# Second norm's rows turned by VectorE blocks and a detour through DRAM instead of 32 TensorE transposes; the sums and low parts of these rows made later

## The chip, the cores and the metric

The kernel runs on one core of one Trainium2 chip. The metric is the device time in microseconds; three runs of the kernel before gave 847.82, 848.09 and 848.74 us, median 848.09. The profiled execution that the rows come from took 847.72 us, with a span of 846.0 us.

## The reference

A decoder layer on x of shape 8 x 128 x 512 (B x S x D), all float32:

```python
x = x + attn(layernorm(x), Wqkv, bqkv, Wo, bo)                    # one head of 128
x = x + xattn(layernorm(x), ctx, mask, position_bias, ln_weight,  # 32 heads of 128
              w_q, w_k, w_v, w_out)
x = x + ffn(layernorm(x), base_W, router_W, lora_A, lora_B)       # 8 experts, top 2
# inside xattn, with h = layernorm(x):
#   q = rmsnorm(h, ln_weight) @ w_q.T ; k = ctx @ w_k.T ; v = ctx @ w_v.T
#   softmax(q k^T + bias, masked) @ v, then @ w_out.T, added to h
```

The second norm is the one in front of `xattn`. The change touches how its rows, normalised twice (layernorm and rmsnorm), come to lie with the feature dimension on the partitions, as the query projections need them.

## The kernel before

Tokens are held as [128 partitions, 8 sequences, 512]. Weights are multiplied in three passes: each float32 operand is split into a high part (ScalarE) and a low part (VectorE), and a product is high*high, high*low, low*high.

**The projections.** A pair of heads is one projection, numbered n. Keys and values of 16 pairs of heads from the context, and the queries of 16 pairs, are made with a seven-product scheme (Strassen-Winograd): 7 slots, each 2 halves of the depth times 3 passes, so 42 matmuls of 128x512. The combined weights are made per projection: GpSimd makes four sums (`sum_weights`, L559, L561, L565, L566), ScalarE the high parts (L1143, `high`), VectorE the low parts (L1505, `low`). What comes out in PSUM is collected by ScalarE (four copies, L1151, `take`) and VectorE (three additions, L1514, `take`). All of this is prepared during projection n for n + 1 (GpSimd's sums: those for n + 1 start when all products of n - 1 are done). On ScalarE the order within a projection is: high part 0, copy 0, high 1, copy 1, high 2, copy 2, high 3, beside work (`then`), copy 3. High 1 waits for the second sum and high 2 for the fourth; the slots of TensorE from the third on wait for those copies (L779, L781).

Projections 2 to 27 (13 iterations of keys, then values) run beside the preparation of everything else. Then come V1 (28), V0 (29), K0 (30), Q0 (31), K1 (32), which are the last of the context's and the first query projection, and then 15 steps, one for each pair of heads, with scores, softmax, values and output.

**Values.** After a values projection VectorE turns the result by 32x32 blocks (L1608, four instructions) into `turned`, and SyncE stores this in DRAM in four transfers with pieces of 128 B (L368). VectorE may not write `turned` again before the store has landed (`v_stored`). From V1 on, there is such a turn in three projections that follow one another (`turn(V1 - 1)`, `turn(V1)`, `turn(V0)`), while before it is every second one.

**The second norm.** ScalarE makes the rows in projections 9 and 10 (L1084). TensorE turns them with 16 transposes before projection 10 and 16 before 12 (L693), ScalarE takes them from PSUM and scales them with ln_weight in 11 and 12 (L1077). These `x_raw` tiles have seven slots: four are loaded, three come from sums of VectorE (`x_sum`, L1660, 4 instructions of 128x1024 with two inputs in SBUF). High parts are 7 copies of ScalarE (L1131), low parts 7 subtractions of VectorE (`x_lows`, L1665, 128x1024, also two inputs in SBUF). They must be ready for Q0. VectorE's `beside` table says after which projection's own work each is done: the residual (`add_normalised`, L1427) after 10 and 12, sums 0 and 1 after 14, the mask (L1675) and then sums 2 and 3 after 16, low parts in twos after 18, 20 and 24, one low part and the mask's reduction (L1678) after 22. GpSimd adds mask and bias (L582) after its sums for 18 and for 20.

**Queues.** SyncE issues all transfers in an order written out by hand (`ahead(k)`, `fetch_heads`): for each k the store of the values (four), the fetch of the next value weights (two), the store of the keys (one), the fetch of the next key weights (two). Each fetch waits until the last low part has been made from the buffer it overwrites.

Of the kernel before, what the change touches and what calls it, by code (L numbers as in the profile page):

```python
# [6 lines left out]
ACT = mybir.ActivationFunctionType  # L7
# [4 lines left out]
P = 128  # L12
B = 8
C = 512
# [51 lines left out]
def decoder_kernel(nc, x, ctx_t, mask, w_qkv, b_qkv, w_o, b_o, ln_w, pos_bias, weights, w_base, w_routed, w_lora_b,  # L66
                   out):
    with ExitStack() as ctx:
# [7 lines left out]
        def put(name, at, shape, dt=F32):  # L76
            return nc.alloc_sbuf_tensor_at(name, shape, dt, offset=at)
# [7 lines left out]
        def sem(name):  # L85
            return ctx.enter_context(nc.semaphore(name))
# [22 lines left out]
        rows = put("rows", rows_at, [P, B, C])  # L109


        xt = [put("xt_hi", x_at, [P, KC, T], F32R), put("xt_lo", x_at + 16 * KB, [P, KC, T], F32R)]
        wq = [put("wq_hi", x_at + 32 * KB, [P, KC * 3 * P + C], F32R),
              put("wq_lo", x_at + 40 * KB, [P, KC * 3 * P + C], F32R)]
# [72 lines left out]
        values = nc.dram_tensor("values", [GROUPS, QUAD, PAIR * B, 4, 4, QUAD], F32).ap()  # L187


        by_blocks = nc.dram_tensor("by_blocks", [PAIR, 4, QUAD, 4, B * QUAD], F32).ap()  # L190

        bank = [ctx.enter_context(nc.psum_tensor(f"bank{i}", [P, BANK], F32)) for i in range(8)]
# [54 lines left out]
        ctx_made = sem("ctx_made")  # L247
        ctx_hi_ready = sem("ctx_hi_ready")
        ctx_lo_ready = sem("ctx_lo_ready")
        x_rows_copied = sem("x_rows_copied")  # L250
        x_made = sem("x_made")
        x_hi_ready = sem("x_hi_ready")
# [65 lines left out]
        def _(sp):  # L318
# [70 lines left out]
            sp.wait_ge(rows_t_done, 4 * KC)  # L389
            sp.dma_start(mask_raw[:, :, :], mask).then_inc(mask_loaded, 16)  # L390
            sp.dma_start(bias[:, :, :], pos_bias[0]).then_inc(bias_loaded, 16)
            with sp.Fori(7, GROUPS - 4) as k:
                ahead(k)
                fetch_heads(0, k + 4, K_COLS)
            ahead(GROUPS - 4)
# [118 lines left out]
        def _(pool):  # L514
# [36 lines left out]
            def sum_weights(p, m, free=None):  # L551


                if free is not None:
                    pool.wait_ge(product_done, free[0])
                pool.wait_ge(raw_loaded[p], 32 * (m + 1))
                a11, a12, a21, a22 = (raw[p][:, n, :] for n in range(4))
                s = w_sum[p]
                pool.tensor_tensor(s[:, 1, :], a21, a22, ALU.add).then_inc(w_made[p], 1)  # L559
                pool.wait_ge(w_made[p], 4 * m + 1)  # L560
                pool.tensor_tensor(s[:, 2, :], s[:, 1, :], a11, ALU.subtract).then_inc(w_made[p], 1)  # L561
                if free is not None:
# [36 lines left out]
            pool.tensor_tensor(wq[1][:, OUT_COLS], raw_a[:, OUT_COLS], wq[0][:, OUT_COLS].bitcast(F32),  # L599
                               ALU.subtract).then_inc(w_o_lo_ready, 1)  # L600
            sum_weights(1, 0)
            for n in range(2, 22):
                sum_for(n)
                if n == 10:
                    root(1, half(0), spans(1, 0))
                    root(1, half(1), spans(1, 1))
                if n == 18:
                    pool.wait_ge(mask_ready, 1)
                    add_mask(0, 0)
                if n == 20:  # L610
                    add_mask(0, 1)
            with pool.Fori(11, GROUPS - 2) as k:
                sum_weights(0, k, (SLOTS * (2 * k - 1),) * 2)
                sum_weights(1, k, (SLOTS * 2 * k,) * 2)
            for n in (V1, V0, K0, Q0, K1):
                sum_for(n)

# [51 lines left out]
        def _(pe):  # L669
# [8 lines left out]
                return ins  # L678

            def turn_rows(layer, i):  # L680
                if i == 0 and layer:
                    pe.wait_ge(out_added, B)
                pe.wait_ge(rows_ready, spans(layer, i))
                if layer == 0:
                    pe.wait_ge(rows_ready_v, 1)
                for c in range(KC):
                    if i:
                        if layer == 1:
                            pe.wait_ge(x_rows_copied, c + 1)
                        else:  # L690
                            pe.wait_ge(xt_lo_ready, c + 1)
# [97 lines left out]
            def project_ctx(n, slots=range(SLOTS), **kw):  # L789
                project(n, n % 2, n // 2, OF_CTX, slots, odd=n % 2 == 1, **kw)  # L790
# [96 lines left out]
            for n in (V1, V0, K0):  # L887
# [177 lines left out]
        def _(act):  # L1065
# [60 lines left out]
            def x_high(slot):  # L1126
                loaded, made = (0, 3, 5), {1: 1, 4: 3, 2: 3, 6: 4}
                act.wait_ge(x_rows_copied, 2 * KC)
                if slot not in loaded:
                    act.wait_ge(x_made, made[slot])  # L1130
                act.copy(tok[OF_X][0][:, slot, :, :], tok_raw[OF_X][:, slot, :, :]).then_inc(x_hi_ready, 1)  # L1131
# [98 lines left out]
            def rows_high(i):  # L1230
# [8 lines left out]
            for k in range(1, 10):  # L1239
                keys_taken(k, beside.get(2 * k))  # L1240
                values_taken(k, beside.get(2 * k + 1))
            with act.Fori(10, GROUPS - 2) as k:
                keys_taken(k)
                values_taken(k)

            def take_last(n, of, odd=False, prepare=True):

# [93 lines left out]

            def split_last_rows(p):
                for m in range(2):
                    act.wait_ge(rows_t_done, 4 * KC + 2 * p + m + 1)
# [32 lines left out]
        def _(dve):  # L1377
# [284 lines left out]
            def x_lows(*some):  # L1662
                for slot in some:
                    dve.wait_ge(x_hi_ready, HIGH_X.index(slot) + 1)
                    dve.tensor_tensor(tok[OF_X][1][:, slot, :, :], tok_raw[OF_X][:, slot, :, :],  # L1665
                                      tok[OF_X][0][:, slot, :, :].bitcast(F32), ALU.subtract).then_inc(x_lo_ready, 1)

            def both_spreads():
                spreads(1, half(0))
                spreads(1, half(1))  # L1670

            def masks(i):
# [4 lines left out]
                else:  # L1677
# [9 lines left out]
            for k in range(1, 13):  # L1687
                for n, taken in ((2 * k, keys_taken), (2 * k + 1, values_taken)):
                    taken(k)
                    if n in beside:  # L1690
                        beside[n]()
                    elif n == 8:
                        own_stats(6, 7)
                        both_spreads()
                    elif n == 16:
                        masks(0)
                        x_sum(2, 3)
                    elif n == 22:
                        x_lows(4)
                        masks(1)  # L1700
            with dve.Fori(13, GROUPS - 2) as k:
                keys_taken(k)
                values_taken(k)
# [249 lines left out]
```

## Time and profile before

| what | value |
|---|---|
| median of 3 runs | 848.09 us (847.82 to 848.74) |
| profiled execution | 847.72 us, span 846.0 us |
| TensorE matmul, busy | 830.9 us, 98% |
| VectorE busy | 642.1 us, 76% |
| ScalarE busy | 414.6 us, 49% |
| GpSimd busy | 363.0 us, 43% |
| DMA | 139.80 MB, mean 165 GB/s |

In the rows PE is TensorE, DVE VectorE, ACT ScalarE, POOL GpSimd, and SPq SyncE's queue of transfers. L followed by a number is a line of the kernel. `<-` leads from an output to its inputs, and in brackets stands how long the engine had been idle before and what released it. A matmul's own duration (390 ns) overlaps with the next one's: the pace is read from the distance of starts.

### The profile page before, as it was taken

How to read it: one execution, taken by the hardware profiler on the slowest of the kernel's cores; microseconds unless marked ns; L12 is line 12 of the kernel's file. 1: busy time of each engine (PE TensorE's matmuls, PEld its weight loads, DVE VectorE, ACT ScalarE, POOL GpSimd, SP SyncE). 2: the span in 40 equal slices, each digit the busy share in tenths (PEclk: the TensorE clock that was granted, in tenths of full speed). 3: DMA queues.
4: the chain of work that ended last, by engine and by line, in shares of the span. 5: the costliest groups of instructions: out<-in, count | busy, mean ns of one | idle time of the engine just before them, and what ended most of it. 6: DMA issues, size and time to landing. Idle time of an engine off the chain costs nothing.

```text
span 846.0 us, 14168 instructions
## 1 busy us (share of the span) xinstructions
PE 830.9 (98%) x4336; PEld 705.7 (83%) x4336; DVE 642.1 (76%) x1118; ACT 414.6 (49%) x1073; POOL 363.0 (43%) x333
## 2 busy tenths in 40 slices
PE   5999999999999999999999999999999999999998
PEld 4788888888778888888888888888888888888897
DVE  6988877788887777578867877678667866786774
ACT  3834455664544444365545654455435553555230
POOL 2413434333553323264565565644564455534200
PEclk9999999999999999999999999999999999999999
DMA  8026577667666667828867675766667675764002
GB/s 297 15 100 172 151 162 171 153 162 162 155 176 184 155 149 141 190 82 246 230 194 221 199 204 177 208 190 188 193 191 207 187 192 183 222 189 111 1 14 87
DMA packets 232611, 139.80 MB, mean 165 GB/s; under 512 B 139776, under 2 KB 206976, under 8 KB 230784
## 3 DMA queue, kind: packets, MB, share of 16 engines
q1 hardware_dynamic: 232576, 139.38, 60.6%
q8 instruction: 16, 0.26, 0.1%
q14 instruction: 19, 0.16, 0.1%
HBM read 90.07 MB, written 49.28 MB: 165 GB/s over the span
## 4 chain that ended last, share of the span: by engine, by line
PE 91%; DVE 3%; DMA 2%; ACT 1%; POOL 1%; SPq 1%; issue 0%; DVEq 0%; POOLq 0%
PE bank L675 76%; PE bank L730 7%; PE bank L821 7%; DMA values<-turned 1%; SPq L368 1%; DVE turned L1608 1%; PE bank L693 0%; DMA acc<-in_x 0%; PE bank L978 0%; DVE xt_lo L1436 0%; ACT w_hi L1143 0%; POOL w_sum L559 0%; POOL w_sum L561 0%; DVE ctx_raw L1526 0%; DVE rows L1415 0%
## 5 line engine op out<-in xcount | busy, mean ns | idle before, releaser
L1151 ACT COPY st<-bank 128x512 f32<-128x512 f32 x192 | 112.6, 587 | 227.2 <-PE bank L675 226.2
L675 PE MATMUL bank<-ctx_hi,w_hi 128*128 128x512 f32 x448 | 176.8, 395 | 1.1 <-ACT st L1151 0.5
L1514 DVE TENSOR_TENSOR st<-bank,st 128x512 f32<-128x512 f32 x144 | 99.5, 691 | 101.1 <-PE bank L675 96.5
L675 PE MATMUL bank<-ctx_hi,w_lo 128*128 128x512 f32 x448 | 174.5, 390 | 0.0
L675 PE MATMUL bank<-ctx_lo,w_hi 128*128 128x512 f32 x448 | 174.5, 390 | 0.0
L559 POOL TENSOR_TENSOR w_sum<-raw 128x256 f32<-128x256 f32 x48 | 40.5, 843 | 223.0 <-PE bank L675 195.4
L627 POOL TENSOR_TENSOR weighed<-probs,row_scale 128x512 f32<-128x512 f32 x60 | 66.1, 1108 | 121.9 <-DVE row_scale L1466 121.4
L675 PEld LDWEIGHTS bank<-ctx_hi,w_hi 128*128 128x128 f32 x448 | 84.1, 188 | 23.4 <-ACT st L1151 4.4
L675 PEld LDWEIGHTS bank<-ctx_hi,w_lo 128*128 128x128 f32 x448 | 84.1, 188 | 17.7
L675 PEld LDWEIGHTS bank<-ctx_lo,w_hi 128*128 128x128 f32 x448 | 84.1, 188 | 16.7
L1092 ACT ACTIVATE probs<-probs,neg_max 128x128 f32<-128x128 f32 x248 | 96.2, 393 | 0.1
L675 PE MATMUL bank<-wo_hi,ot_hi 128*128 128x512 f32 x240 | 95.0, 396 | 0.0
L675 PE MATMUL bank<-wo_hi,ot_lo 128*128 128x512 f32 x240 | 93.6, 390 | 0.0
L675 PE MATMUL bank<-wo_lo,ot_hi 128*128 128x512 f32 x240 | 93.4, 389 | 0.0
L1381 DVE TENSOR_TENSOR acc<-bank,acc 128x512 f32<-128x512 f32 x136 | 89.7, 681 | 4.7 <-PE bank L675 4.7
L1505 DVE TENSOR_TENSOR w_lo<-w_sum,w_hi 128x512 fp32r<-128x512 f32 x96 | 83.1, 866 | 10.8 <-POOL w_sum L565 7.6
L675 PE MATMUL bank<-x_hi,w_hi 128*128 128x512 f32 x224 | 89.1, 398 | 0.0
L675 PE MATMUL bank<-x_hi,w_lo 128*128 128x512 f32 x224 | 87.4, 390 | 0.0
L675 PE MATMUL bank<-x_lo,w_hi 128*128 128x512 f32 x224 | 87.1, 389 | 0.0
L582 POOL TENSOR_TENSOR bias_mask<-mask_add,bias 128x1024 f32<-128x1024 f32 x32 | 77.2, 2433 | 9.0 <-DVE first_probs L1445 9.0
L1103 ACT CAST ot_hi<-bank 128x512 fp32r<-128x512 f32 x66 | 38.5, 586 | 68.4 <-PE bank L821 66.5
L1505 DVE TENSOR_TENSOR w_lo<-raw,w_hi 128x256 fp32r<-128x256 f32 x96 | 67.0, 697 | 3.9 <-ACT w_hi L1143 3.9
(165 smaller groups left out, 1529.8 us busy)
## 6 DMA issues: line engine op xcount, KB each, us to landing
raw<-in_weights SPq DMA_DIRECT2D x128, 256.0 KB, 3.5
values<-turned SPq DMA_DIRECT2D x64, 256.0 KB, 4.4
v<-values SPq DMA_DIRECT2D x64, 256.0 KB, 4.9
by_blocks<-probs SPq DMA_DIRECT2D x30, 512.0 KB, 3.4
probs_t<-by_blocks SPq DMA_DIRECT2D x120, 128.0 KB, 2.8
keys<-st SPq DMA_DIRECT2D x14, 1024.0 KB, 4.9
st<-keys SPq DMA_DIRECT2D x28, 512.0 KB, 5.3
acc<-in_x SPq DMA_DIRECT2D x8, 256.0 KB, 6.4
```

The lines of the kernel that those rows point to most:

```text
L559: pool.tensor_tensor(s[:, 1, :], a21, a22, ALU.add).then_inc(w_made[p], 1)
L582: pool.tensor_tensor(bias_mask[j][:, :, :], mask_add[:, :, :], bias[:, j, :].unsqueeze(1).to_broadcast([P, B, P]), ALU.add).then_inc(bias_ ...
L627: pool.tensor_tensor(weighed[i][:, :, :], of[j][:, half(i), :], row_scale[:, j, half(i)].unsqueeze(2).to_broadcast([P, HALF, P]), ALU.mult ...
L675: ins = pe.matmul(out_ap, lhs[a], rhs[b], start=start and k == 0, stop=stop and k == n - 1, skip_group_check=again)
L730: ins = pe.matmul(banks[i][:, cols(t)], q(HALF * i + t), k(HALF * i + t), start=True, stop=True)
L821: ins = pe.matmul(banks[i][:, cols(t)], v[:, j, b, :], probs_t[j][:, :, b, :], start=True, stop=True)
L1092: ins = act.activation(of[:, b, :], of[:, b, :], ACT.Exp, bias=neg_max[:, j, b:b + 1], accum_out=sums[:, j, b:b + 1])
L1103: act.copy(to(i), banks[i][:, :]).then_inc(ot_hi_ready, 1)
L1151: act.copy(to[:, i, j, :], (y, other, y, y)[which][:, :]).then_inc(act_took, 1)
L1381: dve.tensor_tensor(acc[:, b, :], of[:, :], acc[:, b, :], ALU.add).then_inc(out_added, 1)
L1505: dve.tensor_tensor(w[p][1][:, at, :], of, w[p][0][:, at, :].bitcast(F32), ALU.subtract).then_inc(w_lo_ready[p], 1)
L1514: dve.tensor_tensor(to[:, i, j, :], (other, y, other)[which][:, :], to[:, i, j, :], ALU.add).then_inc(dve_took, 1)
```

## The change

- TensorE no longer turns the rows: 32 transposes and their waits go. The projections 2 to 27 become one loop on TensorE; those of ScalarE, VectorE and GpSimd are all written out (their loops covered the last iterations before).
- VectorE turns the rows by 32x32 blocks: 4 instructions of 128x512 after projection 10 and 4 after 12 (`turn_x`).
- SyncE stores the blocks in DRAM (2 x 4 transfers of 256 KB with pieces of 128 B, at k = 5 and 6) and loads them back (2 x 4 transfers of 256 KB with pieces of 2 KB, at k = 7 and 8) into `x_turned`, which lies where the rows lay.
- ScalarE takes the rows from SBUF in projections 19 and 20 instead of 11 and 12. All that follows is later: high parts in 21 to 27; residual after 14 and 16; sums 0 and 1 after 22; sums 2 and 3, then the mask after 24; the mask's reduction and then three low parts after 26; one low part after 27, two after V1, one after V0. GpSimd's mask additions are after the sums for 26 and 27. Mask and bias are loaded at k = 10.

The core of the diff:

```diff
@@ SyncE
-            for k in range(1, 7):
+            def store_x(i):
+                sp.wait_ge(x_blocks_turned, HALF * (i + 1))
+                for a in range(4):
+                    sp.dma_start(x_by_blocks[i, :, :, :, a, :].rearrange("j c b k -> j (c b) k"),
+                                 x_blocks[i][cols(a, QUAD), :, :, :].rearrange("j c b k -> j (c b) k")
+                                 ).then_inc(x_blocks_stored[i], 16)
+            def load_x(i):
+                sp.wait_ge(x_blocks_turned, B)
+                sp.wait_ge(x_blocks_stored[i], 16 * 4)
+                for d in range(4):
+                    sp.dma_start(x_turned[cols(d, QUAD), :, cols(i, BANK)],
+                                 x_by_blocks[i].rearrange("j (c d) b a k -> j c d (b a k)", c=KC)[:, :, d, :]
+                                 ).then_inc(x_turned_loaded[i], 16)
+            for k in range(1, 11):
                 ahead(k)
                 fetch_heads(0, k + 4, K_COLS)
+                if k == 5:
+                    store_x(0)
+                if k == 6:
+                    store_x(1)
+                if k == 7:
+                    load_x(0)
+                if k == 8:
+                    load_x(1)
+                if k == 10:
+                    load_mask()
@@ GpSimd
-            for n in range(2, 22):
+            for n in range(2, 28):
                 sum_for(n)
...
-                if n == 18:
+                if n == 26:
                     pool.wait_ge(mask_ready, 1)
                     add_mask(0, 0)
-                if n == 20:
+                if n == 27:
                     add_mask(0, 1)
@@ TensorE
-            for n in range(2, 14):
-                if n == 10:
-                    turn_rows(1, 0)
-                if n == 12:
-                    turn_rows(1, 1)
-                project_ctx(n)
-            with pe.Fori(7, GROUPS - 2) as k:
+            with pe.Fori(1, GROUPS - 2) as k:
                 project(2 * k, 0, k, OF_CTX)
                 project(2 * k + 1, 1, k, OF_CTX, odd=True)
@@ ScalarE
+                act.wait_ge(x_turned_loaded[i], 16 * 4)
                 for c in range(KC):
-                    act.wait_ge(rows_t_done, 2 * KC + KC * i + c + 1)
                     slot = ((0, 5), (6, 3))[i][c // 2]
-                    act.activation(tok_raw[OF_X][:, slot, c % 2, :], ROWS_T[1][c][:, :], ACT.Copy,
+                    act.activation(tok_raw[OF_X][:, slot, c % 2, :], x_turned[:, c, cols(i, BANK)], ACT.Copy,
                                    scale=ln_w_cols[:, c:c + 1]).then_inc(x_rows_copied, 1)
...
-            beside = {9: lambda: rows_high(0), 10: lambda: rows_high(1), 11: lambda: take_rows(0),
-                      12: lambda: take_rows(1), 13: lambda: x_highs(0, 3), 14: lambda: x_highs(5),
-                      15: lambda: x_highs(1), 17: lambda: x_highs(4), 18: lambda: x_highs(2), 19: lambda: x_highs(6)}
+            beside = {9: lambda: rows_high(0), 10: lambda: rows_high(1), 19: lambda: take_rows(0),
+                      20: lambda: take_rows(1), 21: lambda: x_highs(0, 3), 22: lambda: x_highs(5),
+                      23: lambda: x_highs(1), 25: lambda: x_highs(4), 26: lambda: x_highs(2), 27: lambda: x_highs(6)}
@@ VectorE
+            def turn_x(i):
+                dve.wait_ge(rows_ready, spans(1, i))
+                for b in range(HALF * i, HALF * (i + 1)):
+                    dve.transpose(x_blocks[i][:, :, b - HALF * i, :],
+                                  rows[:, b, :].rearrange("p (c j) -> p c j", j=QUAD)).then_inc(x_blocks_turned, 1)
-                      10: lambda: add_normalised(0), 12: lambda: add_normalised(1), 14: lambda: x_sum(0, 1),
-                      18: lambda: x_lows(0, 3), 20: lambda: x_lows(5, 1), 24: lambda: x_lows(2, 6)}
+                      10: lambda: turn_x(0), 12: lambda: turn_x(1), 14: lambda: add_normalised(0),
+                      16: lambda: add_normalised(1), 22: lambda: x_sum(0, 1), 27: lambda: x_lows(1)}
-                    elif n == 16:
-                        masks(0)
-                        x_sum(2, 3)
-                    elif n == 22:
-                        x_lows(4)
-                        masks(1)
+                    elif n == 24:
+                        x_sum(2, 3)
+                        masks(0)
+                    elif n == 26:
+                        masks(1)
+                        x_lows(0, 3, 5)
             turn(V1 - 1, GROUPS - 3, 1)
             takes(V1, 0, 1, V0 // 2)
+            x_lows(4, 2)
             turn(V1, GROUPS - 2, 0)
             takes(V0, 1, 0, K0 // 2, odd=True)
+            x_lows(6)
             turn(V0, GROUPS - 1, 1)
```

## Rows read from the trace of the kernel before

**Rows 1.** The page: busy time of TensorE, and the chain that ended last, by engine
```profile
PE 830.9 (98%) x4336; PEld 705.7 (83%) x4336; DVE 642.1 (76%) x1118; ACT 414.6 (49%) x1073; POOL 363.0 (43%) x333
...
PE 91%; DVE 3%; DMA 2%; ACT 1%; POOL 1%; SPq 1%; issue 0%; DVEq 0%; POOLq 0%
```

**Rows 2.** The chain in order of time (start us, us, what)
```profile
52.06 40.83 PE bank L675 x180
...
140.86 1.75 PE bank L693 x16
...
161.67 1.75 PE bank L693 x16
```

**Rows 3.** TensorE's timeline at projection 10's start, in 17, in 25 and in K0
```profile
142.68 0.40 PE L675 MATMUL bank<-ctx_lo,w_hi 128*128 128x512 f32 x1
...
215.15 0.39 PE L675 MATMUL bank<-ctx_hi,w_lo 128*128 128x512 f32 x1
216.02 0.50 PE L675 MATMUL bank<-ctx_hi,w_hi 128*128 128x512 f32 x1 [0.48 <-ACT st L1151]
...
293.59 0.50 PE L675 MATMUL bank<-ctx_hi,w_hi 128*128 128x512 f32 x1
293.93 0.39 PE L675 MATMUL bank<-ctx_lo,w_hi 128*128 128x512 f32 x1
...
344.01 0.39 PE L675 MATMUL bank<-ctx_hi,w_lo 128*128 128x512 f32 x1
344.79 0.47 PE L675 MATMUL bank<-ctx_hi,w_hi 128*128 128x512 f32 x1 [0.39 <-DVE st L1514]
```

**Rows 4.** Timelines of VectorE, GpSimd and ScalarE in projection 25 (start 289.68)
```profile
288.90 2.90 DVE L1665 TENSOR_TENSOR x_lo<-x_raw,x_hi 128x1024 fp32r<-128x1024 f32 x2
...
290.79 1.60 POOL L561 TENSOR_TENSOR w_sum<-w_sum,raw 128x256 f32<-128x256 f32 x1
...
292.43 0.62 ACT L1143 CAST w_hi<-w_sum 128x512 fp32r<-128x512 f32 x1 [0.83 <-POOL w_sum L561]
```

**Rows 5.** The same in projections 17 (start 211.52) and 23 (start 270.64)
```profile
211.34 2.89 DVE L1660 TENSOR_TENSOR x_raw<-x_raw 128x1024 f32<-128x1024 f32 x2
...
211.54 1.61 POOL L559 TENSOR_TENSOR w_sum<-raw 128x256 f32<-128x256 f32 x1 [6.20 <-PE bank L675]
...
270.99 1.21 DVE L1678 TENSOR_REDUCE has_key<-mask_raw 128x8 f32<-128x1024 uint8 x1
...
271.75 0.73 POOL L561 TENSOR_TENSOR w_sum<-w_sum,raw 128x256 f32<-128x256 f32 x1
```

**Rows 6.** VectorE's block transposes, by line (duration ns min/median/max)
```profile
L1477 DVE STREAM_TRANSPOSE probs<-weighed x60: 664/684/715, 366.1 to 758.7; 128x512 f32<-128x512 f32 x60
```

**Rows 7.** Timelines of VectorE and SyncE's queue, from V1 to K0
```profile
318.04 2.49 DVE L1608 STREAM_TRANSPOSE turned<-st 128x512 f32<-128x512 f32 x4
...
320.55 4.45 SPq L368 DMA_DIRECT2D values<-turned  x4
...
326.76 0.69 DVE L1514 TENSOR_TENSOR st<-bank,st 128x512 f32<-128x512 f32 x1
...
328.50 2.49 DVE L1608 STREAM_TRANSPOSE turned<-st 128x512 f32<-128x512 f32 x4 [1.05 <-DMA values<-turned]
...
331.02 6.33 SPq L368 DMA_DIRECT2D values<-turned  x4
...
340.64 2.49 DVE L1608 STREAM_TRANSPOSE turned<-st 128x512 f32<-128x512 f32 x4 [3.67 <-DMA values<-turned]
```

**Rows 8.** SyncE's queue in projections 11 to 13
```profile
160.30 1.80 SPq L328 DMA_DIRECT2D raw<-in_weights  x2
163.66 4.57 SPq L368 DMA_DIRECT2D values<-turned  x4
171.59 1.27 SPq L333 DMA_DIRECT2D raw<-in_weights  x2
```

**Rows 9.** ScalarE's taking of the rows, and GpSimd's waits from 60 to 345 us
```profile
L1077 ACT ACTIVATE x_raw<-bank,ln_w_cols x8: 685/694/708, 157.5 to 170.3; 128x512 f32<-128x512 f32 x8
...
POOL w_sum L559 <- PE bank L675: 175.4, 29, 12.4
```

More of the change, by code:

```diff
@@ L109, in decoder_kernel @@
         rows = put("rows", rows_at, [P, B, C])
+        x_blocks = [put(f"x_blocks{i}", x_at + 8 * KB * i, [P, C // QUAD, HALF, QUAD]) for i in range(2)]
+        x_turned = put("x_turned", rows_at, [P, KC, T])
         xt = [put("xt_hi", x_at, [P, KC, T], F32R), put("xt_lo", x_at + 16 * KB, [P, KC, T], F32R)]
@@ L187, in decoder_kernel @@
         values = nc.dram_tensor("values", [GROUPS, QUAD, PAIR * B, 4, 4, QUAD], F32).ap()
+        x_by_blocks = nc.dram_tensor("x_by_blocks", [2, QUAD, C // QUAD, HALF, 4, QUAD], F32).ap()
         by_blocks = nc.dram_tensor("by_blocks", [PAIR, 4, QUAD, 4, B * QUAD], F32).ap()
@@ L249, in decoder_kernel @@
         ctx_lo_ready = sem("ctx_lo_ready")
+        x_blocks_turned = sem("x_blocks_turned")
+        x_blocks_stored = [sem(f"x_blocks_stored{i}") for i in range(2)]
+        x_turned_loaded = [sem(f"x_turned_loaded{i}") for i in range(2)]
         x_rows_copied = sem("x_rows_copied")
@@ L384, in _, with load_mask @@
             fetch_heads(0, 4, K_COLS)
-            for k in range(1, 7):
+            def store_x(i):
[11 more added lines that the diff above has]
+                                 ).then_inc(x_turned_loaded[i], 16)
+            def load_mask():
+                sp.wait_ge(x_rows_copied, 2 * KC)
+                sp.dma_start(mask_raw[:, :, :], mask).then_inc(mask_loaded, 16)
+                sp.dma_start(bias[:, :, :], pos_bias[0]).then_inc(bias_loaded, 16)
+            for k in range(1, 11):
                 ahead(k)
                 fetch_heads(0, k + 4, K_COLS)
[L389 to L392, printed above, removed]
+                if k == 5:
[8 more added lines that the diff above has]
+                    load_mask()
+            with sp.Fori(11, GROUPS - 4) as k:
                 ahead(k)
@@ L606, in _ @@
                     root(1, half(1), spans(1, 1))
-                if n == 18:
+                if n == 26:
                     pool.wait_ge(mask_ready, 1)
                     add_mask(0, 0)
-                if n == 20:
+                if n == 27:
                     add_mask(0, 1)
-            with pool.Fori(11, GROUPS - 2) as k:
-                sum_weights(0, k, (SLOTS * (2 * k - 1),) * 2)
-                sum_weights(1, k, (SLOTS * 2 * k,) * 2)
             for n in (V1, V0, K0, Q0, K1):
@@ L680, in turn_rows @@
             def turn_rows(layer, i):
-                if i == 0 and layer:
-                    pe.wait_ge(out_added, B)
                 pe.wait_ge(rows_ready, spans(layer, i))
-                if layer == 0:
-                    pe.wait_ge(rows_ready_v, 1)
+                pe.wait_ge(rows_ready_v, 1)
                 for c in range(KC):
                     if i:
[L688 to L691, printed above, removed]
+                        pe.wait_ge(xt_lo_ready, c + 1)
                     for t in range(HALF):
@@ L1128, in x_high @@
                 act.wait_ge(x_rows_copied, 2 * KC)
+                if slot == 0:
+                    for i in range(2):
+                        act.wait_ge(x_blocks_stored[i], 16 * 4)
                 if slot not in loaded:
@@ L1234, in rows_high @@
                 normalise(1, i, range(HALF * i, HALF * (i + 1)))
-            beside = {9: lambda: rows_high(0), 10: lambda: rows_high(1), 11: lambda: take_rows(0),
-                      12: lambda: take_rows(1), 13: lambda: x_highs(0, 3), 14: lambda: x_highs(5),
-                      15: lambda: x_highs(1), 17: lambda: x_highs(4), 18: lambda: x_highs(2), 19: lambda: x_highs(6)}
-            for k in range(1, 10):
+            beside = {9: lambda: rows_high(0), 10: lambda: rows_high(1), 19: lambda: take_rows(0),
+                      20: lambda: take_rows(1), 21: lambda: x_highs(0, 3), 22: lambda: x_highs(5),
+                      23: lambda: x_highs(1), 25: lambda: x_highs(4), 26: lambda: x_highs(2), 27: lambda: x_highs(6)}
+            for k in range(1, GROUPS - 2):
                 keys_taken(k, beside.get(2 * k))
                 values_taken(k, beside.get(2 * k + 1))
-            with act.Fori(10, GROUPS - 2) as k:
-                keys_taken(k)
-                values_taken(k)
             def take_last(n, of, odd=False, prepare=True):
@@ L1343, in split_last_rows @@
                 for m in range(2):
-                    act.wait_ge(rows_t_done, 4 * KC + 2 * p + m + 1)
+                    act.wait_ge(rows_t_done, 2 * KC + 2 * p + m + 1)
                     act.activation(xt[0][:, 2 * m:2 * m + 2, cols(p, 2 * P)],
@@ L1684, in _ @@
                       5: lambda: add_b_o(7), 6: lambda: own_stats(0, 1, 2, 3, 4), 7: lambda: own_stats(5),
-                      10: lambda: add_normalised(0), 12: lambda: add_normalised(1), 14: lambda: x_sum(0, 1),
-                      18: lambda: x_lows(0, 3), 20: lambda: x_lows(5, 1), 24: lambda: x_lows(2, 6)}
-            for k in range(1, 13):
+                      10: lambda: turn_x(0), 12: lambda: turn_x(1), 14: lambda: add_normalised(0),
+                      16: lambda: add_normalised(1), 22: lambda: x_sum(0, 1), 27: lambda: x_lows(1)}
+            for k in range(1, GROUPS - 2):
                 for n, taken in ((2 * k, keys_taken), (2 * k + 1, values_taken)):
@@ L1694, in _ @@
                         both_spreads()
-                    elif n == 16:
+                    elif n == 24:
+                        x_sum(2, 3)
                         masks(0)
-                        x_sum(2, 3)
-                    elif n == 22:
-                        x_lows(4)
+                    elif n == 26:
                         masks(1)
-            with dve.Fori(13, GROUPS - 2) as k:
-                keys_taken(k)
-                values_taken(k)
+                        x_lows(0, 3, 5)
             turn(V1 - 1, GROUPS - 3, 1)
             takes(V1, 0, 1, V0 // 2)
+            x_lows(4, 2)
             turn(V1, GROUPS - 2, 0)
             takes(V0, 1, 0, K0 // 2, odd=True)
+            x_lows(6)
             turn(V0, GROUPS - 1, 1)
```

## The prediction, made before the changed kernel was run

> **What bounds the kernel now.** I read the page first: TensorE is busy 98% of the span, and the chain that ended last runs 91% through it [rows 1]. So only two things can move the time: TensorE's own work, and the short stalls between its matmuls. The chain in order of time gives the pace: 180 matmuls in 40.83 us, 226.8 ns each, with no stall [rows 2]. A projection of 42 is then 9.52 us. TensorE's timeline gives the stalls. From projection 10's start (142.68) to slot 5's wait in K0 (344.79) lie 202.11 us [rows 3]. In it are 20 projections and 29 matmuls more, 869 in all, 197.0 us, and the second sixteen transposes, 1.75 us [rows 2]. What is left, 3.36 us, is stall.
>
> Where it lies shows in the same timeline. In projection 17 the step before slot 3 is 0.87 us instead of 0.23 (215.15 to 216.02), with the small steps after it 1.08 us in all. In 25 the two steps at slot 3 and the two at slot 4 are late by 0.39 us together, and 15, 19 and 21 repeat this (0.43, 0.53, 0.38). In K0 slot 5 is late by 0.55 [rows 3]. 23 has none.
>
> These stalls have one cause. In projection 25 VectorE makes two low parts of x from 288.90 to 291.79; GpSimd's second sum, 0.73 us where VectorE makes a reduction beside it [rows 5], takes 1.60 us; ScalarE's high part 1 waits for it until 292.43, the copy behind it on the same engine is late, and TensorE's slot 3 waits for this copy [rows 4]. In 17 the mask came first on VectorE, so the two sums of x ended later and hit two of GpSimd's sums in full (1.61 us each) [rows 5]. K0 is another case: VectorE's turn waited 3.67 us for the store of the turn before, and the take behind it reached TensorE late [rows 7, 3].
>
> The Trainium skill (SBUF — State Buffer, "SBUF: two separate sides" and "Who interferes with whom") says the same as a mechanism: a VectorE instruction with two inputs in SBUF and a GpSimd instruction that reads SBUF exclude each other for a whole instruction, while a reduction, or one with a single input outside the two-port modes, does not. The trace agrees (1.60 against 0.73 us). It speaks against bunching low parts, as this change does, and for block transposes, which have one input.
>
> **The change part by part.**
>
> *The 32 transposes go.* Two groups of 16 at 1.75 us each [rows 2], on the path in full: -3.50 us. The next late thing, the preparation of weights, did not stall TensorE in 10 to 14, so all of this is gained.
> The Trainium skill (TensorE: Matmul & The Clock Gate, "Part 4: PE-mode transpose") gives about 275 ns for one transpose in a kernel; 32 times this would be a gain of 8.8 us. The row's pace is 1.75/16 = 109 ns; the measurement decides.
>
> *The eight block transposes on VectorE.* The nearest row with permuted blocks has 684 ns each [rows 6]; four in a row take 2.49 us [rows 7]. They take the place of the residual after 10 and 12, which took longer, and single-input block transposes lie beside GpSimd's sums in every even projection without a stall of TensorE. Cost 0. If this cover were gone, at most 2 x 2.49 = 5.0 us; VectorE has some 4 us free in each odd projection, so I take 0.
>
> *The detour.* store_x(0) comes behind the fetch at 160.30+1.80 and takes as long as a store of values (4.57, at worst 6.33 us [rows 8, 7]). It pushes the store of values from 163.66 to about 166.7 (168.5), which then ends at 171.3 (174.8); the weights behind it are issued at 171.59 now. So they come 0 to 3 us later. They were issued some 8 us before GpSimd's sums want them with about 4 us to land, so nothing waits; GpSimd waits for TensorE alone from 60 to 345 us [rows 9]. `turned` is wanted 19 us after its last turn. The loads (eight of 256 KB) come at k = 7 and 8 in the same gap, two projections and more before ScalarE wants them. Cost 0; at worst, were the queue to back up by one more store, 2 x 2 us.
>
> *The taking of the rows* has the same eight instructions (0.69 us [rows 9]) at the same place in a projection, where ScalarE is idle. 0. The residual after 14 and 16 did not stall in 11 and 13. 0. TensorE's loop over 13 instead of 7 iterations: the boundaries at 14, 16 and so on show no step. 0.
>
> *The sums and low parts, before*: 0.43 + 1.08 + 0.53 + 0.38 + 0.39 = 2.81 us of stalls in 15 to 25 go.
>
> *And after*, by taking turns between VectorE and GpSimd:
> - 23 (behind two sums): 0.43, as 15 had. 25 (two sums, then the mask): now the pair comes first, so as in 15 and not as in 17: 0.40.
> - 27 (the reduction, then three low parts). The reduction takes 1.2 us and disturbs nothing [rows 5]. Low parts then run to about 5.6 us after TensorE's start of 27 and hold up three of GpSimd's four sums. The second sum ends at about 2.6, which is hardly late. The fourth ends at 5.2 (if it goes before the third low part) or 6.3 (if behind it). High part 2 and the copy behind it put slot 4 at 6.8 or 7.9 us instead of 5.5: 1.3 to 2.4 us. No row shows three in a row; bounds are 0.4 (two only) and 3.0. I take 2.0, nearer the case where the waiting VectorE goes first, as it does in 17.
> - 28 (one low part): one in front of a projection cost nothing in 23. 0 directly. But it pushes the turn of 318.04 by 1.22.
> - V1 to K0. VectorE's low parts 4 and 2 start when its work for V1 ends (326.76 + 0.69 [rows 7]) and take 2.85; the first store lands 1.2 us later (329.7) and would be waited for anyway. So the second turn starts at 330.3 instead of 328.50 [rows 7]: +1.8. Low part 6 lies within the 3.67 us in which VectorE waited: hidden. The third turn is then at 342.4 and K0's slot 5 late by 1.8 us more; the two low parts cost 29 the usual 0.4, but that is time in which the chain of turns runs on. Stalls of 29 and K0 together: 0.55 + 0.11 before, 2.46 after, +1.8. Bounds: 0.6 (if the second store issues in 4.45 us instead of 6.33, which would take 1.9 off, not all of it to be had), and 5.7 (nothing hidden, four low parts of 1.43).
>
> After: 0.43 + 0.40 + 2.0 = 2.83, and +1.8 in the tail. Sum: -3.50 - 2.81 + 2.83 + 1.8 = -1.7 us. The profiled execution of 847.72 becomes 846.0; it lay 0.37 under the median of the runs, so for the median 848.09 - 1.7 = 846.4. I put it at 846.3.
>
> **The rivals.**
>
> *A, the low parts hardly collide.* If GpSimd gets its turns (27 costs 0.4, the tail 1.2 or less): -3.50 - 2.81 + 1.2 + 1.2 = -3.9, 844.2 us. For it: GpSimd does get in between two low parts. Against it: three in a row leave no pause before 5 us.
>
> *B, slower: the chain of turns from 27 to K0 carries all the low parts.* If the waits of VectorE there hide nothing, because each delay also pushes the store behind it and the queue, the four low parts in it cost 4 x 1.43 = 5.7 instead of 1.8, and 27 costs 3.0: -6.31 + 0.83 + 3.0 + 5.7 = +3.2, 851.3 us. It decides from 3.5 us more than I count. For it: VectorE waits 1.05 us only before the second turn. Against: 3.67 us of wait before the third.
>
> *C, the detour backs up the queue.* A MB of 128 B pieces more, twice, back to back with the values' own: if weights or keys land late, TensorE stalls in 12 to 15 by up to 4 us: 850.3; if by 1 to 2, 847.5, no change. For it: a store of values took 6.33 us instead of 4.45 once. Against: margins of 4 us and more.
>
> *D, a small gain eaten up*: 27 costs 3.0 and the tail 2.5 instead of 2.0 and 1.8: no change, 848.0.
>
> That the rows still hold up something else (the block detour not off the path) would show as a wait of ScalarE in 19; there are 2 projections between, and I give it nothing of its own.
>
> **How the numbers follow.** Main case 55% (845.4 to 847.2), A 18%, D 12%, C 8%, B 7%. A difference of 0.2%, 1.7 us, is about what can be told from no change; the border to faster is at 846.4, inside the main case. Half of the main case and all of A: faster 0.46. The other half, D and part of C: same 0.40. B and the rest of C: slower 0.14. The range from A's 844.2 into D and C: 844.2 to 849.0.
>
> **What would show it.** No L693 between 100 and 300 us; TensorE's distance from the start of 9 to that of 13 is 4 x 9.52 = 38.1 us instead of 41.6. Projections 15, 17, 19 and 21 without steps; 23 and 25 about 0.4 each; 27 about 2 us, at slot 4, with GpSimd's sums of 1.6 us or more beside L1665; K0 late at slot 5 by 2 us or more behind the turn. Wrong if 27 is under 0.5 us, if the tail adds under 0.8 or over 3, or if GpSimd waits for weights in 12 to 15.

## The result and the profile after

The changed kernel takes 844.57 us (median of 6 runs, 844.05 to 845.52) against 848.06 us before (6 runs): a ratio of 0.996, 95% interval 0.995 to 0.997, so 3.5 us faster. The profiled executions took 844.8 and 847.72 us, with spans of 843.1 and 846.0. The forecast was 846.3, its range 844.2 to 849.0, its main case 845.4 to 847.2: the direction is right and the time lies in the range, but outside the main case, and the gain is twice the forecast's.

The page of the changed kernel: busy time, and the chain by engine, answering to [rows 1].

```profile
PE 827.3 (98%) x4304; PEld 703.2 (83%) x4304; DVE 646.3 (77%) x1126; ACT 415.2 (49%) x1073; POOL 362.9 (43%) x333
...
PE 93%; DVE 2%; POOL 2%; ACT 1%; issue 1%; DMA 0%; SPq 0%; DVEq 0%; POOLq 0%
```

The chain in order of time (start us, us, what), from projection 5 to 25. It answers to [rows 2]: 816 matmuls in 185.67 us are 227.5 ns each, with no transpose between them and one small stall (0.40 us in 23).

```profile
98.75 185.67 PE bank L710 x816
...
284.49 1.03 POOL w_sum L597
...
285.59 1.61 POOL w_sum L599
...
288.30 0.93 POOL w_sum L604
...
290.41 9.68 PE bank L710 x41
```

TensorE's timeline at the two largest stalls that are left, in 25 and 27. They answer to [rows 3]: the step before is 0.77 us at 290.41 and 1.96 us at 311.44, where an unstalled one is 0.23.

```profile
289.64 0.40 PE L710 MATMUL bank<-ctx_hi,w_lo 128*128 128x512 f32 x1
290.41 0.50 PE L710 MATMUL bank<-ctx_hi,w_hi 128*128 128x512 f32 x1 [0.37 <-ACT st L1178]
...
309.48 0.39 PE L710 MATMUL bank<-ctx_hi,w_lo 128*128 128x512 f32 x1
311.44 0.50 PE L710 MATMUL bank<-ctx_hi,w_hi 128*128 128x512 f32 x1 [1.58 <-ACT st L1178]
```

Every projection's length less 42 x 226.7 ns, read from the starts of TensorE's timeline, gives the whole account. All others from 2 to 30 are within 0.01 us of zero.

| projection | before | after | forecast for after |
|---|---|---|---|
| 5 | 0.38 | 0.39 | as before |
| 9 and 11 (transposes) | 3.51 | 0 | 0 |
| 15, 17, 19, 21 | 2.42 | 0 | 0 |
| 23 | 0 | 0.40 | 0.43 |
| 25 | 0.39 | 0.94 | 0.40 |
| 27 | 0 | 1.90 | 2.0 |
| 29 and K0 (30) | 0.66 | 0.61 | 2.46 |
| sum | 7.36 | 4.24 | |

The difference is 3.12 us. The first matmuls of the last query projection (759.34 and 756.43 us) and the spans lie only 2.9 apart, because this execution of the changed kernel came to projection 2 0.35 us later (64.50 against 64.15), and 0.1 us more was gained behind K0.

VectorE and GpSimd in projection 27 of the changed kernel (start 304.24), answering to [rows 4, 5]. The three low parts run into one another for 4.74 us, and the last three of GpSimd's sums take 1.60, 1.54 and 1.71 us. ScalarE's high part 2 waited 2.24 us for the fourth.

```profile
303.68 1.21 DVE L1708 TENSOR_REDUCE has_key<-mask_raw 128x8 f32<-128x1024 uint8 x1
304.93 4.74 DVE L1689 TENSOR_TENSOR x_lo<-x_raw,x_hi 128x1024 fp32r<-128x1024 f32 x3
...
305.30 1.60 POOL L599 TENSOR_TENSOR w_sum<-w_sum,raw 128x256 f32<-128x256 f32 x1
307.05 1.54 POOL L603 TENSOR_TENSOR w_sum<-raw,w_sum 128x256 f32<-128x256 f32 x1
308.55 1.71 POOL L604 TENSOR_TENSOR w_sum<-raw 128x256 f32<-128x256 f32 x1
...
310.28 0.62 ACT L1170 CAST w_hi<-w_sum 128x512 fp32r<-128x512 f32 x1 [2.24 <-POOL w_sum L604]
```

The three turns of the tail and the stores, answering to [rows 7]. The second store issues in 4.50 us instead of 6.33; its last transfer lands 7.9 us after the issue began instead of 9.6, and the third turn waits 2.07 us instead of 3.67.

```profile
316.24 2.48 DVE L1632 STREAM_TRANSPOSE turned<-st 128x512 f32<-128x512 f32 x4
...
327.45 2.48 DVE L1632 STREAM_TRANSPOSE turned<-st 128x512 f32<-128x512 f32 x4
...
329.95 4.50 SPq L378 DMA_DIRECT2D values<-turned  x4
...
337.88 2.49 DVE L1632 STREAM_TRANSPOSE turned<-st 128x512 f32<-128x512 f32 x4 [2.07 <-DMA values<-turned]
```

SyncE's queue in 12 and 13, answering to [rows 8], then the stores of values behind the two loads, and ScalarE's first high part in 14.

```profile
159.74 5.95 SPq L398 DMA_DIRECT2D x_by_blocks<-x_blocks  x4
165.73 5.89 SPq L378 DMA_DIRECT2D values<-turned  x4
171.67 2.26 SPq L343 DMA_DIRECT2D raw<-in_weights  x2
174.03 0.56 SPq L372 DMA_DIRECT2D keys<-st  x1
...
200.46 9.58 SPq L378 DMA_DIRECT2D values<-turned  x4
...
219.52 8.85 SPq L378 DMA_DIRECT2D values<-turned  x4
...
179.99 0.41 ACT L1170 CAST w_hi<-raw 128x256 fp32r<-128x256 f32 x1
```

The keys' store landed at 179.96 us, and this high part, which waits for it, started at 179.99, 0.86 us after projection 14's first matmul instead of the 0.68 of 15, 16 and 17. TensorE lost nothing by it.

### The profile page after: what moved, and what is told of

It reads as the page before. It is cut to its first block, busy times and chain, and to the rows that moved or that the text cites. A ratio compares the mean times of both kernels' runs of the same rounds, so it can differ in the third digit from the quotient of the medians.

```text
span 843.1 us, 13993 instructions
## 1 busy us (share of the span) xinstructions
PE 827.3 (98%) x4304; PEld 703.2 (83%) x4304; DVE 646.3 (77%) x1126; ACT 415.2 (49%) x1073; POOL 362.9 (43%) x333
## 4 chain that ended last, share of the span: by engine, by line
PE 93%; DVE 2%; POOL 2%; ACT 1%; issue 1%; DMA 0%; SPq 0%; DVEq 0%; POOLq 0%
PE bank L710 78%; PE bank L759 7%; PE bank L850 7%; POOL w_sum L599 1%; POOL w_sum L604 0%; DMA acc<-in_x 0%; PE bank L1001 0%; DVE xt_lo L1460 0%; POOL w_sum L597 0%; ACT w_hi L1170 0%; DVE ctx_raw L1550 0%; DVE rows L1439 0%; ACT ctx_hi L1147 0%; PE bank L777 0%; PE bank L860 0%
```

## The experiments

Ratios are to the kernel before, run on the same chip.

### Is the transposes' time gained in full? (b1_eight_transposes)

```diff
-                    for t in range(HALF):
+                    for t in range(HALF) if layer == 0 else (HALF - 1,):
                         ins = pe.transpose(ROWS_T[layer][c][:, cols(t)],
```

> The kernel before, with 8 of the 32 transposes of the second norm left (one of four in each group; three quarters of the rows are not turned, all waits stay). If the transposes lie on the path in full, at 109 ns each, 24 of them take 2.63 us away: ratio 0.9969, both groups of 16 shrink from 1.75 to 0.44 us. If the next late thing took their place (a rival: the preparation of weights is the bound beside them), under 1.5 us. It also gives another sample of K0's stall and of the second store of values in the tail: 0.55 us and 6.3 us if they belong to the order of the work, less if they were this execution's own.

844.54 against 847.88 us, ratio 0.996 (0.9946 to 0.9974). The chain of waits has both groups at 0.44 us instead of 1.75 [rows 2]:

```profile
141.47 0.44 PE bank L693 x4
...
161.00 0.44 PE bank L693 x4
```

9 to 12 lost 2.57 us of their excess (3.53 to 0.96; forecast 2.63). Nothing took its place. But the kernel was 0.67 us better still: K0's stall was gone as well, with nothing changed in the tail. (The run leaves three quarters of the rows unturned, so its output is not the layer's; its instructions otherwise stay.)

### Where did the tail's 1.8 us go? (b2_tail_lows, b3_loop_written_out)

The core of b2's change. b3 only writes VectorE's last loop out (`range(1, 14)`, the separate loop of one iteration gone): the order of the work stays, the place of the code moves.

```diff
-                      18: lambda: x_lows(0, 3), 20: lambda: x_lows(5, 1), 24: lambda: x_lows(2, 6)}
-            for k in range(1, 13):
+                      18: lambda: x_lows(0, 3), 20: lambda: x_lows(5), 27: lambda: x_lows(1)}
+            for k in range(1, 14):
...
             takes(V1, 0, 1, V0 // 2)
+            x_lows(4, 2)
...
             takes(V0, 1, 0, K0 // 2, odd=True)
+            x_lows(6)
```

> The kernel before, with four low parts of x moved to where the changed kernel has them (one after 27, two after V1, one after V0; VectorE's last loop written out). The term that failed in the forecast: by it, 29 and K0 together stall 2.5 us instead of 0.66, and 21 and 25 lose 0.77, so +1.0 us. Rival (a fetch of instructions of 16 KB held up the second store in the kernel before, and the place of that fetch moves with the code): the store issues in 4.5 us where no fetch meets it, 29 and K0 stall 0.6, and the kernel is 0.8 us faster; where a fetch still meets it, the store takes over 6 us and the first number holds. So the store's duration and the fetch's place have to go together.

> The kernel before with VectorE's last loop (one iteration) written out and nothing else. Both theories: within 0.3 us of before if the fetch of instructions still meets the second store of values in the tail. By the theory that the fetch's place decides, K0's stall is 0.55 us where a store meets a 16 KB fetch and 0 to 0.1 where it does not; by the theory that the order of the work alone decides, it is 0.55 here too, whatever the fetch does.

b2: 847.96 against 847.88 us, ratio 1.0001 (0.9991 to 1.0011). b3: 1.0004 (0.9993 to 1.0015). The medians can't tell them from before; the traces can. The kernel before, DMA from 331 to 337 us: the digits and GB/s are 40 slices of 0.15 us.

```profile
DMA  0000000039999998999999999930001110019999
GB/s 0 0 0 0 0 0 0 0 67 204 203 308 188 185 166 154 166 189 198 205 203 210 206 207 196 172 48 15 11 11 11 11 11 10 11 21 161 206 203 203
...
q8 instruction: 1, 0.02, 1.6%
```

One fetch of instructions of 16 KB lies in the second store, and later in it the queue moves almost nothing (10 to 21 GB/s) for 1.4 us: the next transfer had not been issued. The same store of b3 issues in 4.51 us:

```profile
331.89 4.51 SPq L368 DMA_DIRECT2D values<-turned  x4
```

The place of that 16 KB fetch, from the fetches' records of each trace:

| kernel | second store, us | 16 KB fetch at | issue took | stalls of 29 and K0 |
|---|---|---|---|---|
| before | 331.0 to 337.4 | 332.7 | 6.33 | 0.66 |
| b1 | 329.0 to 333.5 | 336.0 | 4.51 | 0.0 |
| b3 | 331.9 to 336.4 | 338.9 | 4.51 | 0.0 |
| b2 (low parts in the tail) | 331.3 to 336.9 | 331.8 | 5.56 | 1.37 |
| after (low parts in the tail) | 329.9 to 334.4 | 339.7 | 4.50 | 0.61 |
| after, a second sample | 329.5 to 334.0 | 343.5 | 4.51 | 0.70 |

The low parts in the tail cost 0.6 to 0.7 us without a fetch (b3 to after) and 0.7 with one (before to b2); a fetch costs about 0.7 more. So b2's stall of 1.37 lies between the numbers expected of it (2.5 with the order of the work alone, 0.6 without a fetch), its issue of 5.56 too. Even with a fetch in the store the low parts added 0.7 us to the tail, not 1.8.

The other stores of values bear this out. The kernel before has three with a 16 KB fetch in them, not one; b3's store in the place of the first takes 4.38 us. The third store of the changed kernel's second sample has a fetch that the first sample lacks, and takes 5.87 instead of 5.17 us, with the same kernel (both have a fetch of 8 KB in it). The first two lines are of before, the last of the second sample:

```profile
85.75 6.21 SPq L368 DMA_DIRECT2D values<-turned  x4
...
184.62 6.14 SPq L368 DMA_DIRECT2D values<-turned  x4
...
339.96 5.87 SPq L378 DMA_DIRECT2D values<-turned  x4
```

In all thirteen traces nine stores have a 16 KB fetch in them and took 5.56 to 6.33 us; 126 have no fetch of instructions in them and took at most 4.77 (those beside the block transfers, from 150 to 250 us, are left out where a kernel has these). So a long issue and a 16 KB fetch go together in every trace. No run moved a fetch on purpose with nothing else changed, and how the one acts on the other stays open.

### Does the detour cost anything? (a1_no_detour)

```diff
-                if k == 5:
-                    store_x(0)
...
-                act.wait_ge(x_turned_loaded[i], 16 * 4)
+                act.wait_ge(rows_ready, spans(1, i))
...
-                    ... x_turned[:, c, cols(i, BANK)], ACT.Copy,
+                    ... rows[:, HALF * i + c, :], ACT.Copy,
...
-                      10: lambda: turn_x(0), 12: lambda: turn_x(1), 14: lambda: add_normalised(0),
+                      14: lambda: add_normalised(0),
```

> The changed kernel without the eight block transposes on VectorE, the eight stores and the eight loads (ScalarE takes the rows as they lie, so the queries' input is not turned). The forecast: all this is hidden, so no change against the changed kernel, within 0.3 us (ratio to before 0.996). If the detour had a hidden price (queue backed up, VectorE late), this is faster than the changed kernel by 1 us or more.

844.89 us, ratio 0.9964 (0.995 to 0.9979). Span 843.2 against 843.1, and the stalls the same to 0.06 us. It costs nothing. What it takes is the margin: without it the keys' store lands at 175.61 us and ScalarE starts at 179.84, with it 179.96 and 179.99.

### How near is the queue to its end? (a4_stores_twice, a5_two_more_stores)

```diff
-                for a in range(4):
-                    sp.dma_start(x_by_blocks[i, :, :, :, a, :]...
+                for n in range(8):        # a5: range(6), and n < 2
+                    a = n % 4
+                    sp.dma_start(x_by_blocks[i + 2 * (n < 4), :, :, :, a, :]...
```

> The changed kernel with each of the eight stores of the blocks issued twice (the first to a place of its own), 2 MB more in 128 B pieces, in front of the values' stores and the weights. The forecast's margin: weights are issued about 8 us before they are wanted, with 4 us to land; the second set delays the queue by about 6 us. If the margin is as read, TensorE loses 0 to 1 us and GpSimd waits for weights for the first time; if the queue had been near its end already (rival C), it loses 3 us or more in 12 to 16.

858.75 us, ratio 1.0123 (1.0107 to 1.0139): by the ratios 14 us slower than the changed kernel, 8.31 us in 14 and 5.43 in 16. That is what was expected if the queue had been near its end already (rival C). The wait that ended last was not for the weights. ScalarE waits with its first work of 14 for the keys' store of 12 (`k_stored`), as it is about to overwrite the buffer. Timelines of SyncE, GpSimd, ScalarE and TensorE:

```profile
158.66 11.78 SPq L399 DMA_DIRECT2D x_by_blocks<-x_blocks  x8
170.48 6.38 SPq L378 DMA_DIRECT2D values<-turned  x4
176.90 2.17 SPq L343 DMA_DIRECT2D raw<-in_weights  x2
179.18 0.89 SPq L372 DMA_DIRECT2D keys<-st  x1
...
182.20 0.72 POOL L598 TENSOR_TENSOR w_sum<-raw 128x256 f32<-128x256 f32 x1 [10.13 <-DMA raw<-in_weights]
...
185.44 0.40 ACT L1171 CAST w_hi<-raw 128x256 fp32r<-128x256 f32 x1 [6.60 <-DMA keys<-st]
...
180.54 0.39 PE L711 MATMUL bank<-ctx_hi,w_lo 128*128 128x512 f32 x1
186.38 0.80 PE L711 MATMUL bank<-ctx_hi,w_hi 128*128 128x512 f32 x1 [5.45 <-ACT st L1179]
186.97 0.63 PE L711 MATMUL bank<-ctx_lo,w_hi 128*128 128x512 f32 x1
187.40 0.63 PE L711 MATMUL bank<-ctx_hi,w_lo 128*128 128x512 f32 x1
```

The weights were late too: GpSimd's first sum started 4.15 us after projection 14 did (178.05), instead of 0.24 in the changed kernel. It was hidden behind the longer wait.

> The changed kernel with two of the four stores of the blocks doubled each time (6 transfers instead of 4, twice). With four more each time, the store of the keys was issued 5.2 us later (179.18 instead of 174.03), ScalarE waited 6.6 us for it and 14 stalled 8.3 us. If that store is the point that gives way and its margin is 1 to 1.5 us as read (issued 174.03, landing in 4.5 to 5.9, first copy of 14 at 180.5), two more transfers (about 3 us) cost 1.5 us or more in 14, so 2 to 4 us in all. If the queue only gives way at some depth of transfers, two more cost nothing.

851.33 us, ratio 1.0031 (1.002 to 1.0042): 6.3 us slower than the changed kernel on the same chip (845.0). Its profiled execution (854.18) is the longest of seven; in it 14 stalls 1.95 us and 16 6.05. The stall in 14 is as expected; the sum is more than the 2 to 4 expected. The second delay starts from a queue already late (the store of the blocks issues in 10.79 us instead of 8.50), and of its 6.05 us only 3.10 are idle time: most of the rest is TensorE's slower pace behind it (last section). In the changed kernel the keys' store has no margin (landed 179.96, ScalarE 179.99). The fetch of weights, where the forecast had looked, had 1.9 us (landed 177.48, first sum for 15 at 179.37).

### Do VectorE and GpSimd take turns? (a2_lows_apart, a3_mask_apart)

```diff
 # a2
-                      ... 27: lambda: x_lows(1)}
+                      ... 27: lambda: x_lows(1), 23: lambda: x_lows(0), 25: lambda: x_lows(3)}
...
-                        x_lows(0, 3, 5)
+                        x_lows(5)
 # a3
+                      23: lambda: masks(0)}
...
                         x_sum(2, 3)
-                        masks(0)
```

> The changed kernel with its three low parts of x no longer together after 26: one after 23, one after 25, one after 26. If the stall of 1.9 us in 27 comes from VectorE holding GpSimd's sums up three times in a row, it goes in full, and one low part in front of a projection costs 0 in 24, 26 and 27: -1.9 us against the changed kernel. Rival (any two-input instruction there costs its share, 0.4 us for each): 1.9 becomes 1.2 us, spread over three projections.

843.85 us, ratio 0.9949 (0.9933 to 0.9965). 27 fell from 1.90 to 0.13 and 24 stayed at 0, as the first theory had it. But 26 stalled 0.88 us, which neither expected. There the low part after 25 and the turn push VectorE's second low part of the weights into GpSimd's mask addition, and that holds it:

```profile
297.86 2.58 POOL L620 TENSOR_TENSOR bias_mask<-mask_add,bias 128x1024 f32<-128x1024 f32 x1
...
298.11 2.89 DVE L1529 TENSOR_TENSOR w_lo<-w_sum,w_hi 128x512 fp32r<-128x512 f32 x1
...
301.66 0.50 PE L710 MATMUL bank<-ctx_hi,w_hi 128*128 128x512 f32 x1 [0.59 <-DVE st L1538]
```

> The changed kernel with the mask made after 23 instead of behind the two sums after 24. The mask's instruction took 1.22 us there instead of 0.69 and GpSimd's third sum 1.01. If it takes turns with GpSimd as the two-input ones do, 25 stalls 0.4 us instead of 0.94, and 24 nothing: -0.5 us. If it is GpSimd's mask addition or the two sums alone that make the 0.94, nothing changes in 25.

844.21 us, ratio 0.9954 (0.9938 to 0.9971). 25 fell from 0.94 to 0.51 us, 24 has no stall, and GpSimd's third sum is back to 0.74. So the mask's instruction, of one input, does take turns with GpSimd, which the forecast had as harmless.

### A faster version (v1_between, v2_between; after_again)

```diff
+            between = {20: lambda: x_sum(0), 21: lambda: x_sum(1), 22: lambda: x_sum(2), 23: lambda: x_sum(3),
+                       24: lambda: x_lows(5), 27: lambda: x_lows(1), V1: lambda: x_lows(4),
+                       V0: lambda: x_lows(2), K0: lambda: x_lows(6)}
...
                 low(p, m, 1)
+                if n in between:
+                    between[n]()
```

This is v2; v1 had them one projection later, with low parts in 25 and 26 too. Both also add the output bias more evenly in 2 to 5, and v2 takes rows and high parts one projection earlier and makes two low parts after 22 and 23.

> A version meant to be faster: the changed kernel with every sum and all but one low part of x put one to a projection (21 to K0) behind VectorE's second low part of the weights, where VectorE waits 1.5 us for TensorE and GpSimd has finished its sums; the last low part alone after 25, mask after 24 and reduction after 26 alone; the output bias added two sequences at a time after 2 to 5. If the stalls come from VectorE and GpSimd meeting, those of 23 (0.40), 25 (0.94), 27 (1.90), 29 (0.45) and 5 (0.39) all go: -4.0 us against the changed kernel, 840.6 us. If an instruction of 1.22 us is too long for the gap and makes the takes late, stalls of 0.3 us come in each of ten projections and half of the gain is lost.

843.75 us, ratio 0.9945 (0.9932 to 0.9959). The stalls named are gone, but for 25's, and no gap was too short, but the low part in 25 met the mask addition and took 3.42 us:

```profile
287.33 2.85 POOL L620 TENSOR_TENSOR bias_mask<-mask_add,bias 128x1024 f32<-128x1024 f32 x1
...
287.84 3.42 DVE L1695 TENSOR_TENSOR x_lo<-x_raw,x_hi 128x1024 fp32r<-128x1024 f32 x1
```

This stalled 25 by 1.27 and 26 by 1.88 us and took 3.2 of the 4.0 us back.

> The faster version again, with nothing of x beside GpSimd's two mask additions: in the run before it these held VectorE's low parts for 3.4 and 2.9 us and cost 1.27 us in 25 and 1.88 us in 26. The rows of x are taken one projection earlier (18, 19); sums in the gaps of 20 to 23, low parts in the gaps of 24, 27, V1, V0 and K0, two alone after 22 and 23, none in 25 and 26. If the mask additions were the whole cause, no stall over 0.2 us is left from 2 to K0 and it comes out 3.9 us under the changed kernel (3.85 in 23 to K0 and 0.39 in 5, less 0.3 for the odd remnant). If gaps are too short for a 1.22 us instruction when the projection also has a turn (20, 22, 24), 0.3 us each comes back there.

840.50 us, ratio 0.9908 (0.9893 to 0.9923), and the changed kernel beside it:

> The changed kernel itself once more, for a comparison on the same chip and as a second sample of its tail: 0.996 of before. By the theory that the fetch of instructions decides over K0's stall, the second store of values issues in 4.5 us with no 16 KB fetch beside it, and K0 stalls 0.1 to 0.2 us again; if the place of the fetch moves from one execution to the next, it may be 6 us and 2 us.

845.00 us, 0.9963 (0.9949 to 0.9976), span 842.6; v2's is 839.0, 3.6 us less. v2's chain from projection 1 to Q0, and VectorE in the gap of 24:

```profile
51.70 293.46 PE bank L710 x1294
```

```profile
277.11 0.68 DVE L1529 TENSOR_TENSOR w_lo<-w_sum,w_hi 128x512 fp32r<-128x512 f32 x1
277.71 1.22 DVE L1695 TENSOR_TENSOR x_lo<-x_raw,x_hi 128x1024 fp32r<-128x1024 f32 x1
278.88 0.69 DVE L1538 TENSOR_TENSOR st<-bank,st 128x512 f32<-128x512 f32 x1
```

1294 matmuls at 226.8 ns, the same pace as the stretch without a stall in [rows 2]: the low part takes its undisturbed 1.22 us and nothing is late.

## Why the prediction was right, and where its sum was off

The direction held, and so did the mechanism of all terms but the tail's: the transposes' time is gained in full, and VectorE and GpSimd take turns. The time lies 0.4 us above the range's lower end because one term, the tail, was wrong by 1.85 us, which the range covered only through rival A; that is partly luck. By its own steps:

- *The transposes, -3.50*: measured -3.51 in 9 and 11, and 24 of 32 removed alone gave 2.57 of 2.63.
- *Stalls of 15 to 25 before, -2.81*: gone, but for 25, which came back larger.
- *Block transposes and detour, 0*: shown by leaving them out. But the margins of 4 us and more were not there: 1.9 us for the weights and none for the keys' store, queued behind all of them, for which ScalarE started 0.18 us late. In the kernel before, that store landed at 178.61 and ScalarE started at 182.99, 4.4 us later. Of these, 3.0 went because the projections come earlier without the transposes, and 1.35 because the store landed later. The loads were not harmless to the queue either: the stores of values behind them took 9.58 and 8.85 us, where the forecast allowed for one more store at worst. That the term came out as 0 was thus partly luck. Rival C named keys in passing and priced the risk at 4 us; two more transfers each time cost 6.3.
- *23 and 27*: 0.40 and 1.90, forecast 0.43 and 2.0. Taking turns instruction by instruction gives the size.
- *25, 0.40*: measured 0.94. The term is short by 0.54 because the mask's instruction was taken as harmless; a3 gave 0.43 of it back.
- *The tail, +1.8*: this is the step that failed; measured -0.05. The first two turns came nearly as forecast (0.95 and 1.69 us later against their projections, forecast 1.22 and 1.8). Wrong was the next one: 6.33 us for the second store was carried over as if it belonged to the order of the work, and the store landed 1.7 us sooner. The forecast's own sign of being wrong, a tail that adds under 0.8, came about. The bound of 0.6 more (the store in 4.45 us) was written down and not taken, and was itself too high. That a store took 6.33 "once" was a misreading too: two others of the same trace took 6.21 and 6.14.

The last two, +0.5 and -1.85, and 27's -0.1 make -1.4 us: from -1.7 to the -3.1 of the traces. Rival A's time (844.2) was close, and its tail of 1.2 us or less came true, but not for A's reason: 27 did cost 1.90, the low parts do collide.

## What to carry to other kernels

When one engine is busy 98% of the span, count its instructions, multiply by their unstalled pace and take the difference per stage. Here this list of stalls held all of the change, and moving VectorE's two-input instructions into gaps where GpSimd was idle was worth more (4.5 us in the medians, 0.4 of it from the output bias) than the 32 transposes (3.5 us). Before adding transfers to a queue, look at every transfer behind them and its first waiter, the stores that guard a buffer too, and count that the waiter itself comes earlier by what the change gains. A duration that stands out among its like (6.33 beside 4.45 and 4.59) needs its own cause before it is carried into a sum.

## What the runs showed of the hardware

- A one-input TENSOR_SCALAR from uint8 to float32 (128x1024) took 1.22 us beside GpSimd's sums and 0.69 alone, and a sum beside it 1.01 instead of 0.74; a reduction over the same mask disturbed nothing (1.21 us). The Trainium skill (SBUF — State Buffer, "Who interferes with whom") counts `tensor_scalar` among the operations that can take the shared ports and has `tensor_reduce` never doing so; the traces agree.
- It works in both directions: VectorE's low parts took 2.89 and 3.42 us behind a GpSimd addition of 2.6 to 2.85, instead of 0.68 and 1.22.
- Four transfers of 256 KB in 128 B pieces, with a 16 KB fetch of instructions during their issue, took 5.56 to 6.33 us to issue (nine of nine, in six kernels' traces; four of them hold one of 8 KB as well); with no fetch at most 4.77 (126 of 126). With one of 8 KB in the first 0.8 us they took at most 4.73 us, with a later one mostly 5.16 to 5.40.
- After TensorE had been idle for 5.45 us (a4, in 14) the granted clock was 0.50 of full from 186.38 to 191.67 us, its level of 1.2 GHz, and matmuls started 0.43 us apart instead of 0.23, eleven times before the pace came back. After 1.61 us idle (a5, in 14) the granted clock stayed at 1.00 and the pace at 0.23; after 3.10 us (a5, in 16) they were 0.50 and 0.43, and the projection was 6.05 us longer. After 3.51 us (a4, in 16) eight steps were slow, and it was 5.43 us longer.
